# The first octet's convolution bands loaded from ScalarE's DMA queue, and the zeroing of the second band slot moved later on ScalarE

**Trace summary.** How to read it: one execution, slowest core, us unless ns; L and a number is a source line. 1 busy time by engine, 2 the same in 40 slices (tenths; PEclk the granted TensorE clock), 3 DMA queues, 4 the chain that set the end, 5 groups by cost and what they waited for, 6 DMA issues and landing times.

```text
span 70.9 us, 1368 instructions; the slowest of 8 cores (69.1 to 70.9 us)
## 1 busy us (share of the span) xinstructions
PE 59.7 (84%) x430; PEld 56.6 (80%) x430; DVE 50.5 (71%) x113; ACT 44.0 (62%) x116; POOL 37.5 (53%) x67
## 2 busy tenths in 40 slices
PE   4999997729979999995999999999999999993000
PEld 4999896629959999994997987799999999992000
DVE  2962229994974896999999999273993996897300
ACT  3990523752499999999987443314649999950000
POOL 6900230499937998998798544000003289099200
PEclk9999999999999999999999999999999999999975
DMA  0878999999999999999999999989960598999981
GB/s 5 263 178 213 283 322 309 314 323 363 321 309 344 301 356 360 333 302 330 342 193 193 233 295 144 151 218 255 262 245 17 43 111 85 142 138 125 191 309 39
DMA packets 7766, 16.42 MB, mean 232 GB/s; under 512 B 848, under 2 KB 3408, under 8 KB 7760
## 3 DMA queue, kind: packets, MB, share of 16 engines
q1 hardware_dynamic: 6896, 14.97, 72.5%
q0 software_dynamic: 720, 1.31, 16.0%
q10 hardware_dynamic: 144, 0.07, 0.4%
HBM read 13.13 MB, written 3.41 MB: 233 GB/s over the span
## 4 chain that ended last, share of the span: by engine, by line
PE 38%; SPq 23%; DMA 23%; DVE 5%; issue 2%; DVEq 0%
PE ps L1300 32%; DMA pack_g_sb<-pack_g_dram 23%; SPq L455 10%; SPq L437 8%; SPq L453 5%; DVE bands L965 3%; DVE stage L1061 1%; PE ps L1168 1%; PE ps L1121 1%; PE ps L1191 1%; PE ps L1177 1%; PE ps L1184 1%; DVE stage L1070 0%; PE ps L1199 0%; PE ps L1103 0%
## 5 line engine op out<-in xcount | busy, mean ns | idle before, releaser
L1300 PE MATMUL ps<-bands,xT 128*128 128x192 f32 (+1 forms) x256 | 40.8, 306 | 1.8 <-DMA bands<-bands_dram 1.8
L1300 PEld LDWEIGHTS ps<-bands,xT 128*128 128x128 f32 x256 | 36.4, 188 | 2.2 <-DVE xT L422 1.9
L848 DVE BATCH_NORM_STATS2 bn<-stage 128x6 f32<-128x512 f32 x24 | 15.4, 682 | 1.4 <-DMA stage<-x_rows_dram 1.3
L822 POOL DMA_DIRECT2D out_dram<-stage x5 | 4.5, 905 | 14.1 <-DVE stage L1061 14.1
L1157 PE MATMUL ps<-pack_b_sb,xn 128*128 128x128 f32 x54 | 7.9, 273 | 0.9 <-DVE xn L890 0.9
L1309 PE MATMUL ps<-ones_sb 128*128 128x128 f32 x36 | 7.1, 387 | 1.0 <-POOL ones_sb L660 1.0
L1309 PEld LDWEIGHTS ps<-ones_sb 128*128 128x128 f32 x36 | 6.9, 299 | 1.0 <-POOL ones_sb L660 1.0
L1157 PEld LDWEIGHTS ps<-pack_b_sb,xn 128*128 128x128 f32 x54 | 6.2, 140 | 1.4 <-DVE xn L890 0.8
L1061 DVE SCALAR_TENSOR_TENSOR stage<-ps,wt,stage 128x256 f32<-128x256 f32 (+1 forms) x10 | 5.9, 590 | 1.8 <-ACT stage L558 1.3
L422 ACT COPY xT<-ps 128x512 f32<-128x512 f32 (+2 forms) x12 | 5.9, 495 | 1.7 <-PE ps L1157 1.5
L546 ACT COPY y_own<-ps 128x384 f32<-128x384 f32 x12 | 5.6, 473 | 2.0 <-PE ps L1300 1.9
(11 more groups left out here) (103 smaller groups left out, 75.6 us busy)
## 6 DMA issues: line engine op xcount, KB each, us to landing
stage<-x_rows_dram SPq DMA_DIRECT2D x12, 512.0 KB, 14.4
out_dram<-x_tiles_dram SPq DMA_DIRECT2D x2, 640.0 KB, 10.1
bands<-bands_dram SPq DMA_DIRECT2D x8, 140.0 KB, 10.3
stage<-x_rows_dram SPq DMA_DIRECT2D x4, 256.0 KB, 10.9
stage<-x_rows_dram SPq DMA_DIRECT2D x1, 1024.0 KB, 10.6
bands<-bands_dram SPq DMA_DIRECT2D x8, 110.0 KB, 10.7
out_dram<-stage POOLq DMA_DIRECT2D x3, 256.0 KB, 5.0
xT<-xT SPq DMA_DIRECT2D x2, 288.0 KB, 6.1
```

The source lines that it names most:

```text
L848: last = nc.vector.bn_stats(bn6[:, q, j, half, :], x_slot(q)[:, j, half * 512:half * 512 + 512])
L1300: ins = nc.tensor.matmul(pairs[:, :, places, :], xT[:, c, parity, m * BC:m * BC + P], rhs, start=(n == 0), stop=(n == 3))
```

**Old kernel.**

| | us |
|---|---|
| median of 3 runs | 73.76 (71.89 to 74.41) |
| time of the profiled execution | 72.7 |
| its span on the slowest core (core 5) | 70.9 |
| spans of the other cores | 69.1 to 70.7 |
| busy: PE, DVE, ACT, POOL | 59.7, 50.5, 44.0, 37.5 |
| queue q1 (SyncE's and the engines' transfers), MB | 14.97 |
| mean granted TensorE clock | 0.982 |

**Reference program.**

```python
def _dwconv(x, w, b, pad):
    y = lax.conv_general_dilated(x, w, (1, 1), [(pad, pad), (pad, pad)], feature_group_count=x.shape[1], dimension_numbers=DN)
    return y + b[None, :, None, None]

def _L0_conv_ref(x, w3, b3, w5, b5, w7, b7, w_pw, b_pw, w_a1, b_a1, w_a2, b_a2):
    x3, x5, x7 = _dwconv(x, w3, b3, 1), _dwconv(x, w5, b5, 2), _dwconv(x, w7, b7, 3)
    x_out = jnp.einsum('bchw,oc->bohw', jnp.concatenate([x3, x5, x7], axis=1), w_pw) + b_pw[None, :, None, None]
    g = jnp.mean(x_out, axis=(2, 3))
    h = _mish(g @ w_a1.T + b_a1)
    weights = jax.nn.softmax(h @ w_a2.T + b_a2, axis=1)
    return jnp.einsum('bk,bkchw->bchw', weights, jnp.stack([x3, x5, x7], axis=1))

x = x + _L0_conv_ref(_gn(x), ...)    # _gn: group norm, 32 groups of 4 channels
```

**Modification.** Bands 0 are issued by ScalarE, after its first table load, and no longer by SyncE between x0 and x1; they wait for the zeroing of slot 0 as before. ScalarE's zeroing of slot 1 stood where that issue stands now; it now stands behind the two copies that spread the tap constants out of `pack_b`. SyncE's load of bands 1 still waits for that zeroing.

```diff
+        def load_bands(engine, n):
+            slot = n % BAND_RING
+            if n < BAND_RING:
+                engine.wait_ge(bands_zeroed[slot], 1)
+            else:
+                engine.wait_ge(conv_done, OCTET * (n - BAND_RING + 1))
+            for o, (lo, hi) in enumerate(REACHED):
+                engine.dma_start(bands[o:P:OCT, slot, lo:hi, :].rearrange("p w x -> p (w x)"),
+                                 t[f"bands{o}"][:, n, :]).then_inc(bands_in[slot], 16)
 @block.sync
             sp.dma_start(x_slot(0)[:, 2:NJ, :], t["x_rows"][0, 2:NJ, :, :].rearrange("j p x -> p j x")).then_inc(x_in[0][NJ - 1], 16)
-            load_bands(0)
             load_x(1)
             load_x(2, range(2))
-            load_bands(1)
+            load_bands(sp, 1)
             load_x(2, range(2, NJ))
 @block.scalar
             act.wait_ge(zeroed, 2)
             nc.scalar.activation(warm[:, :], ones[0:1, 0:1], ACT.Exp)
-            nc.scalar.activation(bands[:, 1, :, :].rearrange("p w x -> p (w x)"), ones[:, 0:1].broadcast_to((P, OCTET * NS * W)),
-                                 ACT.Copy, scale=0.0).then_inc(bands_zeroed[1], 1)
+            load_bands(nc.scalar, 0)
             nc.scalar.activation(xT[P // 2:P, DOUBLED * OCTET:OC, 1, (WINDOWS - 1) * BC:WINDOWS * BC],
...
                                   .broadcast_to((TAP_ROWS, NQ - 1, NBQ, OC))).then_inc(taps_spread, 1)
+            nc.scalar.activation(bands[:, 1, :, :].rearrange("p w x -> p (w x)"), ones[:, 0:1].broadcast_to((P, OCTET * NS * W)),
+                                 ACT.Copy, scale=0.0).then_inc(bands_zeroed[1], 1)
             reach_part(0)
```

More of the change, by code:

```diff
@@ L427, in _ @@
         def _(sp):
[L428 to L438, removed]
             def shift(octet):
@@ L472, in _ @@
             sp.dma_start(packs["pack_g"][:, :], t["pack_g"][:, :]).then_inc(gate_in, 16)
-            load_bands(2)
+            load_bands(sp, 2)
             shift(2)
@@ L480, in _ @@
             fill_out(0)
-            load_bands(3)
+            load_bands(sp, 3)
             shift(3)
```

**Estimate beforehand.** PE was taken to set the end, with GpSimd's chain from x0 rows 2 and 3 delaying octet 1's turn. 1.5 us lost minus 0.6 taken back gave +0.9 us: 74.6 us, range 72.6 to 76.2.

**Effect.** Run time went up by 3.5%.

| | before | after |
|---|---|---|
| median time | 73.02 us (10 runs) | 75.44 us (9 runs) |
| ratio to before, 95% interval | | 1.0353 (1.0243 to 1.0462) |
| spans of the cores in the profiled execution | 69.1 to 70.9 us | 70.5 to 74.5 us |

The change makes the kernel slower, by 3.5% of about 73 us: some 2.6 us. The ratio compares fast executions with fast ones, and the profiled execution of after (76.27 us) is a slow one, whose core 2 lay long at the low TensorE clock and so ends at 74.5 us.

The account below looks back on a forecast made before the run.

Parts of the forecast that it names:

- The two paths from the late rows to PE: Late x0 rows 2 and 3 delay VectorE's last placement (PE starts 0.5 us later) and GpSimd's chain (octet 1's turn, about 22.5).
- bands 0 would land some microseconds earlier: At the start: bands 0 on a second queue share the DMA engines with pack_b and x0, landing earlier at their cost.
- x0's last rows 1.5 us later: At the start: x0 rows 2 and 3, behind the bands' bytes, land up to 2.2 us later, by estimate 1.5.
- 0.6 us taken back later: At PE's idle at 32.88 us, the other channels' statistics: perhaps 0.6 of the 1.5 us recovered if VectorE catches up.
- the moved zeroing holds SyncE back by 0.5 to 1.5 us and costs nothing: Zeroing ends near 11 to 12 us, delaying bands 1 and all behind by 0.5 to 1.5 us; queued transfers cover it.
- The sum: Whole kernel: 1.5 us lost at octet 1's turn minus 0.6 us taken back gives +0.9 us, 74.6 us.

**Why the prediction had the direction and undersized the loss.**

**Main cause.** Bands 0 (500 KB), moved to ScalarE's queue, share the DMA engines with x0 rows 2 and 3, so those rows land about 2.4 us later: GpSimd's first strip, which waits for them, starts at 15.38 us for 12.98 on the mean of the cores. GpSimd then works almost without a gap to the scale that the normalising of octet 1 needs, and PE gets to the turn of that octet 2.9 us later on the mean, 1.9 us on the one core whose TensorE clock held. On every core whose clock held through that stretch, 29 over seven profiled executions (before the change, after it and with variants of either), that turn came 7.6 to 7.8 us behind the first strip, wherever the strip lay. The kernel took 75.44 us for 73.02, ratio 1.0353. Loading the bands ahead of those rows on SyncE's own queue, with no second queue, gave a ratio of 1.0278 with the strip 2.0 us late. The Trainium skill, "DMA: Bandwidth & Descriptors", in "Issuing engines are not separate DMA queues", says that transfers run on the same 16 DMA engines and interleave whichever engine issued them, and that a second issuer saves only the time of issuing; the trace agrees, with x0 rows 2 and 3 taking 12.2 us from issue to landing for 10.6 on core 5.

**The two paths from the late rows to PE: right.** The prediction let them hold VectorE's last placement, and through GpSimd's strips and scale the turn of octet 1. On core 5 the convolution started at 16.18 us for 15.46, released by the placement (forecast about 16), and the turn came at 23.09 us for 21.04 (forecast about 22.5). Of the two the second binds: with the placement put ahead of the statistic, the convolution started at 15.12 us on the mean of the cores instead of 16.50, and the turn still came at 22.74 us, against 20.77 before the change.

**The step that bands 0 would land some microseconds earlier: wrong.** With that placement put ahead of the statistic, PE, no longer held by it, still waited for the bands until 14.6 to 15.7 us, where before the change it started at 14.1 to 15.5 us. The four transfers took 8 to 9 us each, although only the 64 KB of `pack_a` stood ahead of them in their queue. The change paid with x0's landing and got no earlier start at all.

**The term "x0's last rows 1.5 us later": too small.** The measured shift of the strip was 1.7 us on core 5, up to 3.7 us on another and 2.4 us on the mean. The prediction had 2.2 us in hand, between the landing of those rows and that of the bands, took it for the bound, and went on with 1.5 us for which it had no row. Neither held on every core: the shift was 1.7 to 1.9 us on five cores and 3.2 to 3.7 us on three. Why those three moved so much more is open.

**The term "0.6 us taken back later": the right place, and too small.** On the one core whose clock held after the change (core 7), turn 1 moved from 20.93 to 22.83 us and PE's end from 64.25 to 65.19 us: 1.9 us late, 0.9 us left, so 1.0 us taken back. On core 5, 0.9 of its 2.05 us were taken back by the statistics of the other channels, at 34.00 us. On most cores the trace before had idle of 0.5 to 0.8 us ahead of the statistics of the other channels at about 32 us, and after the change there was none. With PE kept busy by six spare matmuls, the turn was 2.05 us late on the mean of the cores and the end 1.1 us.

**What the sum left out: TensorE's clock.** Ahead of the convolution PE was now idle for 2.1 to 3.6 us, and the granted clock then fell to half (1.2 of 2.4 GHz) on 7 of 8 cores; before, on 1. The first 12 products took up to 3.78 us instead of 2.04, and on the worst core PE stayed at half until 26 us, where the turn of octet 1 slipped to 26.02 us.

Its share can be told from each core's own strip. With six spare matmuls in that gap the clock was full on all cores from 14.5 us on, and PE's end came 50.0 to 50.1 us behind the first strip on every core. After the change it came 50.4 to 50.5 us behind it on six cores and 52.65 us on core 2. At a lag of 50.04 us the mean strip of 15.38 us would give PE's end at 65.42 us, an estimate; it was 66.03, and before the change 64.08. With the placement put ahead of the statistic instead, the clock fell on six cores too, but on five of them the lag was 49.98 to 50.03 us: there PE, which had started sooner, lost the time where it would have been idle ahead of the turn of octet 1. So in those executions about 1.3 us at PE's end stem from the late rows and 0.6 us from the clock, half of that from core 2 alone.

The fall is not of one execution alone: the granted clock, on the mean of the cores, was 0.930 to 0.966 in 18 executions of the changed kernel on two chips, 0.960 to 0.983 in 20 of the kernel before, and 0.974 to 0.990 in the 4 with the spare matmuls. In the time, the ratio with the spare matmuls was 1.0292 (1.0239 to 1.0344), between the 1.0353 of the change and the 1.0243 (1.0072 to 1.0413) that the same code gave on another chip: the time doesn't resolve the clock's share. The Trainium skill, "TensorE: Matmul & The Clock Gate", in "HAM oscillation — how this bites in real kernels", describes a matmul kernel whose waits for transfers let the clock fall, so that the products behind each wait start slow; the trace agrees, with the 3.06 to 3.78 us of the first 12 products on the seven cores for 2.04 us.

**The step that the moved zeroing holds SyncE back by 0.5 to 1.5 us and costs nothing: right.** The zeroing ended between 10.0 and 11.4 us on the eight cores, somewhat sooner than the forecast 11 to 12. SyncE, rid of bands 0, was there before it and waited 2.9 to 3.6 us, but issued bands 1 only 0.6 us later than before on the mean (10.84 us for 10.28). The zeroing moved alone gave 0.9967 (0.9927 to 1.0007) with the issue at 10.71 us.

**The sum.** Forecast +0.9 us, counted from 73.7 us; by the ratio it was about +2.6 us. That the measured 75.44 us lie within 0.9 us of the forecast 74.6 is in part luck, as the kernel before measured 73.02 us. Within 2% had the chance of 0.66 and did not come; slower by over 2% had 0.26 and did. Of the 2.6 us, about 1.3 us at PE's end are the late rows and 0.6 us the clock, both means over the cores of one execution each. The rest isn't broken down: the time is that of the slowest of 8 cores, and the cores scattered more after the change (70.5 to 74.5 us, before 69.1 to 70.9). With only two of the four transfers (250 of 500 KB) moved to ScalarE's queue, the strip was 1.5 us later instead of 2.4.

**What to carry to other kernels.**

When the DMA engines are busy, ask of a load that is issued earlier or from another engine whether it only reorders the bytes, as it did here. Find the load that becomes later, and follow it to every engine that waits for it, not just the engine that waited for the load you moved. The gap between the two landings in the trace (2.2 us here) gives the size of the shift, but it is no bound: 1.7 to 3.7 us came of it. And where a wait ahead of a matmul stage grows, here to 2.1 to 3.6 us, look at the granted clock behind it: on 8 cores there are 8 chances for one to fall, and the slowest core is the time.

**What the runs showed of the hardware.**

- A nearly empty second queue got no quick service beside a full one: transfers of 110 to 140 KB took 8 to 9 us to land on ScalarE's queue, while SyncE had issued 5.3 MB on its own by 6.9 us.
- The length of PE's idle alone didn't settle whether the clock falls: on core 7 after the change it was idle 3.15 us and kept the full clock, on core 5 it was idle 2.63 us and fell. Before the change core 3 was idle 2.19 us and fell, and with the placement put ahead of the statistic core 3 was idle 1.93 us and fell.
- Once fallen, the clock stayed at half for different times: on core 2 after the change until 26 us, on core 5 only until about 20 us.
